# A slot table of token numbers in place of scattered rows in a fused attention and expert kernel

## What was changed

The slot table holds one word for each slot, the number of its token, with zeros for empty slots. The numbers are scattered to it, 24 of the 64 scatters ahead of group 0 and 40 at places in groups 0 and 1, without rows of tokens. An expert tile loads its 128 numbers and GpSimd gathers the rows of `xn_scratch` by them. The results go to their slots by plain transfers of SyncE, and an output tile gathers the rows of both slots of its tokens by two indirect transfers of GpSimd. The zeroing of rows (eight stores of 1156.5 KB) is left out. The expert weights load in groups 0 and 1, the experts begin at 2.2 groups in place of 3, and the output tiles are spread over the stretch behind them. The last eight output tiles lie closer together, use further PSUM banks, and add up on VectorE in another order.

```diff
 # first phase, GpSimd
-            nc.gpsimd.memset(zeros, 0.0).then_inc(zeros_ready, 1)
-            nc.gpsimd.iota(m["token_row"][:], [[2 * P, TILES], [1, 2]], base=0, channel_multiplier=2)
...
+            nc.gpsimd.iota(m["tokens"][:], [[P, TILES]], base=0, channel_multiplier=1)
+            nc.gpsimd.iota(empty[:], [[0, MOE_TILES]], base=0, channel_multiplier=0).then_inc(empty_ready, 1)
+            pool.wait_ge(empty_ready, 1)
+            pool.dma_start(slots_dram.rearrange("(p k) c -> p (k c)", p=P), empty[:]).then_inc(m["emptied"], 16)
...
-                    pool.dma_start(slots_dram.rearrange("(i j p) c -> p i j c", p=P, j=ZERO_TILES)[:, bass.ds(n, 1)],
-                                   zeros.rearrange("p (o j) c -> p o j c", o=1)).then_inc(zeroed, 16)
 # places
-FIRST_MOE = 3
-SPREAD_FROM = 12
+IDS_RING = 8
+EARLY_SCATTERS = 24
+SPREAD_FROM = 11
+FIRST_EXPERT = 2.2 * GROUP_COUNT
-FIRST_OUT = GROUP_COUNT * FIRST_MOE + GAP * (MOE_TILES + 3)
+FIRST_OUT = FIRST_EXPERT + GAP * (MOE_TILES + 3)
 OUT_GAP = (GROUP_COUNT * (GROUPS - 0.4) - FIRST_OUT) / (TILES - LAST_OUT)
-               for t, v in enumerate((12, 9, 6, 3, 0, -2, -4, -6), TILES - LAST_OUT)}}
+               for t, v in enumerate((12, 9.5, 7, 4.5, 0, -1.1, -2.2, -3.3), TILES - LAST_OUT)}}
+SCATTER = {2 + 9 * i // 4: i + EARLY_SCATTERS for i in range(2 * TILES - EARLY_SCATTERS)}
 # SyncE
-            def load_rows(k):
-                wait(sp, scattered[k % 2], 64 * (k // 2))
-                for which in range(2):
-                    sp.dma_start(rows[:, k % 2, :, which, :C], rows_view[k]).then_inc(rows_loaded[k % 2], 16)
-            def load_slot(k):
-                r = k % MOE_RING
-                wait(sp, y_sent[r], 16 * (k // MOE_RING))
-                sp.dma_start(x_in[:, r], slot_view[k]).then_inc(x_loaded[r], 16)
+            def load_ids(k):
+                if k == 0:
+                    sp.wait_ge(scattered, 16 * 2 * TILES)
+                wait(sp, x_turned, k - IDS_RING + 1)
+                sp.dma_start(ids[:, k % IDS_RING], slot_view[k]).then_inc(ids_loaded[k % IDS_RING], 16)
+            def send(k):
+                sp.wait_ge(y_copied, k + 1)
+                sp.dma_start(y_view[k], y_out[:, k % MOE_RING]).then_inc(y_sent[k % MOE_RING], 16)
-                    if n < FIRST_MOE and s % 4 == 1 and (n, s) != (FIRST_MOE - 1, 9):
-                        load_expert(sp, a, 3 * n + s // 4, w_moe[:, 3 * n + s // 4], w_loaded)
+                    if n < 2 and s % 3 == 1:
+                        load_expert(sp, a, 4 * n + s // 3, w_moe[:, 4 * n + s // 3], w_loaded)
 # GpSimd
-            def scatter(k):
-                wait(pool, scattered[k % 2], 64 * (k // 2))
-                nc.gpsimd.tensor_copy(rows[:, k % 2, :, :, C:].bitcast(U32).rearrange("p j w o -> p j (w o)"),
-                                      m["token_row"][:, 2 * k:2 * k + 2, :]).then_inc(ids_ready, 1)
-                pool.wait_ge(ids_ready, k + 1)
-                pool.wait_ge(rows_loaded[k % 2], 32 * (k // 2 + 1))
-                for j in range(2):
-                    for which in range(2):
...
+            def scatter(i):
+                t, which = i // 2, i % 2
+                nc.gpsimd.indirect_dma_start(
+                    slots_dram, bass.IndirectOffsetOnAxis(ap=m["slot"][:, which, t:t + 1], axis=0),
+                    m["tokens"][:, t:t + 1], None).then_inc(scattered, 16)
+            def gather(k):
                 r = k % MOE_RING
-                wait_alone(pool, y_copied, k + 1, m["passed"])
+                wait_alone(pool, ids_loaded[k % IDS_RING], 16 * (k // IDS_RING + 1), m["passed"])
+                wait(pool, x_turned, k - MOE_RING + 1)
                 nc.gpsimd.indirect_dma_start(
-                    y_dram, bass.IndirectOffsetOnAxis(ap=x_in[:, r, C:].bitcast(U32), axis=0),
-                    y_out[:, r], None).then_inc(y_sent[r], 16)
+                    x_in[:, r], None, xn_dram,
+                    bass.IndirectOffsetOnAxis(ap=ids[:, k % IDS_RING, :], axis=0)).then_inc(x_loaded[r], 16)
+            def gather_rows(t):
...
+                wait(pool, two_ready, t - OUT_RING + 1)
+                wait(pool, first_ready, t - OUT_RING + 1)
+                for which in range(2):
+                    nc.gpsimd.indirect_dma_start(
+                        y_in[:, r, which], None, y_dram,
+                        bass.IndirectOffsetOnAxis(ap=m["slot"][:, which, t:t + 1], axis=0)).then_inc(y_loaded[r], 16)
             values(0)
+            for i in range(EARLY_SCATTERS):
+                scatter(i)
 # VectorE, the last eight output tiles: expert part and bias first, attention last
+            def add_heads(t):
+                r = t % OUT_RING
+                dve.wait_ge(projected, t + 1)
+                dve.wait_ge(two_ready, t + 1)
...
+                nc.vector.tensor_tensor(result[:, r], out_banks[t][:, C:], two[:, r], ALU.add).then_inc(result_ready, 1)
```

More of the change, by code:

```diff
@@ L154, in project_phase @@
             "part0_ready rest_ready part1_ready part2_ready v_in_psum v_ready")
-        zeros = m["zeros"]
-        spare = sb("spare", [P, MOE_TILES], U32)
-        zeros_ready, zeroed, spare_ready = semaphores(nc, stack, "zeros_ready zeroed spare_ready")
+        empty = sb("empty", [P, MOE_TILES], U32)
+        ones_ready, empty_ready = semaphores(nc, stack, "ones_ready empty_ready")
         x_loaded = m["x_loaded"]
@@ L321, in _ @@
             rounds(pool, body)
-            pool.wait_ge(zeroed, 16 * NSUP)
+            pool.wait_ge(m["emptied"], 16)
         @block.tensor
@@ L561 @@
           for n in range(GROUPS) for s in range(NS) for h in range(HG)]
-EXPERTS_PER_GROUP = 8
-GAP = GROUP_COUNT / EXPERTS_PER_GROUP
+FIRST_EXPERT = 2.2 * GROUP_COUNT
+GAP = GROUP_COUNT / 8
 LAST_OUT = 8
@@ L575, in expert_slots @@
 def expert_slots(after):
-    return {slot_at(GROUP_COUNT * FIRST_MOE + GAP * (k + after)): k for k in range(MOE_TILES)}
-FIRST_OUT = GROUP_COUNT * FIRST_MOE + GAP * (MOE_TILES + 3)
+    return {slot_at(FIRST_EXPERT + GAP * (k + after)): k for k in range(MOE_TILES)}
+FIRST_OUT = FIRST_EXPERT + GAP * (MOE_TILES + 3)
 OUT_GAP = (GROUP_COUNT * (GROUPS - 0.4) - FIRST_OUT) / (TILES - LAST_OUT)
@@ L587, in out_slots @@
             **{slot_at(GROUP_COUNT * GROUPS - 120 * v + 100 * last): t
-               for t, v in enumerate((12, 9, 6, 3, 0, -2, -4, -6), TILES - LAST_OUT)}}
-SLOT_LOAD, X_TURN, X_COPY = expert_slots(-1.3), expert_slots(0), expert_slots(0.05)
-UP = [expert_slots(v) for v in (0.3, 0.48, 0.66, 0.84)]
+               for t, v in enumerate((12, 9.5, 7, 4.5, 0, -1.1, -2.2, -3.3), TILES - LAST_OUT)}}
+SCATTER = {2 + 9 * i // 4: i + EARLY_SCATTERS for i in range(2 * TILES - EARLY_SCATTERS)}
+IDS_LOAD, GATHER, X_TURN, X_COPY = expert_slots(-1.8), expert_slots(-1.1), expert_slots(0), expert_slots(0.05)
+UP = [expert_slots(v) for v in (0.36, 0.52, 0.68, 0.84)]
 GATE, SILU, INNER = expert_slots(0.88), expert_slots(1), expert_slots(1.12)
@@ L595 @@
 Y_COPY, SEND = expert_slots(1.95), expert_slots(2.1)
-OUT_LOAD, OUT_FIRST, OUT_BIASED, OUT_PRE, OUT_TURN, OUT_HIGH = (out_slots(v) for v in (-9, -1, -1, 1, 0, 0.5))
-OUT_LOW, OUT_PROJECT, OUT_TWO, OUT_RESULT, OUT_STORE = (out_slots(*v) for v in ((1.5, 1), (4.5, 1.7), (6, 2.7), (6.5, 3), (7.5, 4)))
+OUT_LOAD, OUT_GATHER, OUT_FIRST, OUT_BIASED, OUT_PRE = (out_slots(*v) for v in ((-9,), (-7.5, -9), (-1, -2.5), (-1, -2.5), (1, -1.5)))
+OUT_TURN, OUT_HIGH, OUT_LOW, OUT_PROJECT = (out_slots(*v) for v in ((0,), (0.5,), (1.5, 1), (5, 1.7)))
+OUT_TWO, OUT_RESULT, OUT_STORE = (out_slots(*v) for v in ((6.5, -0.5), (7, 2.7), (8, 3.7)))
 def core_phase(nc, m, a, parts_dram, xn_dram, slots_dram, attn_dram, y_dram, out):
@@ L613, in core_phase @@
         heads_t = sb("heads_t", [P, 2, 4, GC])
-        rows = sb("rows", [P, 2, 2, 2, ROW])
-        x_in, y_out = sb("slot_in", [P, MOE_RING, ROW]), sb("slot_out", [P, MOE_RING, C])
+        ids = sb("ids", [P, IDS_RING, 1], U32)
+        x_in, y_out = sb("slot_in", [P, MOE_RING, C]), sb("slot_out", [P, MOE_RING, C])
         xt, ht = sb("sx", [P, 2, KC, P]), sb("sh", [P, 2, KC, P])
@@ L619, in core_phase @@
         ps_x, ps_gu = ps("ps_x", [P, SW]), ps("ps_gu", [P, 2, SW])
-        ps_out = (ps_gu[:, 0], ps_gu[:, 1])
+        out_banks = [ps_gu[:, t % 2] for t in range(TILES - LAST_OUT)] + [
+            ps_gu[:, 0], ps_gu[:, 1], ps_x[:], ps_gu[:, 0], ps_gu[:, 1], ps_x[:], ps_s[:, 0], ps_s[:, 1]]
         a_hi, a_lo = (sb(v, [P, 2, KC, P], F32R) for v in ("a_hi", "a_lo"))
@@ L626, in core_phase @@
         (x_turned, x_copied, gu_done, gate_ready, silu_ready, inner_ready, h_turned, h_copied, y_done, y_copied,
-         ids_ready, w_loaded) = semaphores(
+         scattered, w_loaded) = semaphores(
             nc, stack, "x_turned x_copied gu_done gate_ready silu_ready inner_ready h_turned h_copied y_done y_copied "
-            "ids_ready experts_loaded")
+            "scattered experts_loaded")
```

(82 more changed lines are left out.)

28 lines of the change are left out of this document (6 added, 22 removed).

## The computation

```python
# x: (4, 1024, 256) float32; 16 heads of 16; 8 experts, 256 -> 256 -> 256, two for each token
xn = layernorm(x)
q, k, v = split_heads(xn @ Wq + bq), split_heads(xn @ Wk + bk), split_heads(xn @ Wv + bv)
scores = where(causal, einsum('bhqd,bhkd->bhqk', q, k) * scale, -inf)
attn = einsum('bhqk,bhkd->bhqd', softmax(scores), v) @ Wo + bo
topk_logits, selected = top_k(xn @ Wr, 2)
router_probs = softmax(topk_logits)
for e in range(8):
    w_e = where(selected == e, router_probs, 0.0).sum(axis=-1, keepdims=True)
    g, u = clip(silu(xn @ Wg[e]), -7, 7), xn @ Wu[e]
    ffn += ((g * u) @ Wd[e]) * w_e
out = x + attn + ffn
```

## Where the time went without the edit

| | before |
|---|---|
| median of three executions | 1057.55 us |
| profiled execution, its own time | 1060.0 us |
| its span | 1058.3 us |
| TensorE busy | 871.6 us (82%) |
| VectorE, ScalarE, GpSimd busy | 625.6, 532.0, 356.8 us |
| DMA | 125.07 MB, 110949 packets |
| 500 to 600 us (experts and attention) | TensorE 94.95, VectorE 59.88, ScalarE 56.56, GpSimd 23.22 us busy |
| 900 to 1000 us (outputs and attention) | TensorE 90.16, VectorE 67.89, ScalarE 66.14, GpSimd 48.98 us busy |
| 1030 to 1058 us (tail) | TensorE 13.62, GpSimd 12.31 us busy |

### One profiled run, no edit

One profiled execution on the slowest core, in us unless ns is written; L12 is line 12 of the kernel. 1 busy time (PEld: TensorE's weight loads), 2 busy tenths in 40 slices (PEclk: granted clock), 3 DMA queues, 4 the chain that ended last, 5 costly groups with the idle time before them and its releaser, 6 DMA issues.

```text
span 1058.3 us, 17031 instructions
## 1 busy us (share of the span) xinstructions
PE 871.6 (82%) x5074; PEld 472.0 (45%) x5074; DVE 625.6 (59%) x1895; ACT 532.0 (50%) x1238; POOL 356.8 (34%) x460
## 2 busy tenths in 40 slices
PE   0787907878494999999999999999999997989874
PEld 0677701222121455555555555555555543444333
DVE  4766658766272565655656565656566566777322
ACT  1344500346261555565555555555556565666662
POOL 5344510365553122212121212222221224445553
PEclk9988955699695999999999999999999999999997
DMA  5577895768785616161523426161616126754442
GB/s 176 183 254 231 282 158 81 115 192 190 200 198 159 87 41 96 41 105 46 87 60 64 78 56 91 41 105 42 95 41 106 46 58 129 171 147 130 121 148 75
DMA packets 110949, 125.07 MB, mean 118 GB/s; under 512 B 30224, under 2 KB 87824, under 8 KB 110864
## 3 DMA queue, kind: packets, MB, share of 16 engines
q1 hardware_dynamic: 97680, 92.49, 41.4%
q0 software_dynamic: 8960, 27.34, 8.4%
q10 hardware_dynamic: 4224, 4.19, 1.2%
HBM read 71.35 MB, written 52.24 MB: 117 GB/s over the span
## 4 chain that ended last, share of the span: by engine, by line
PE 54%; DMA 10%; DVE 6%; ACT 5%; issue 5%; POOL 3%; SPq 1%; POOLq 0%; DVEq 0%; ACTq 0%
PE ps_gu L1088 12%; PE ps_o L1070 11%; PE ps_s L1056 9%; PE ps_ring L1030 8%; PE ps_gu L1103 7%; DMA slots_scratch<-rows,slot 3%; DMA rows<-xn_scratch 3%; ACT prob L902 3%; PE ps_gu L1133 3%; POOL slots_scratch L776 2%; DVE masked_out L923 2%; DMA we<-heads_scratch 2%; PE ps_ring L1040 2%; PE ps_x L1097 1%; PE ps_x L1080 1%
## 5 line engine op out<-in xcount | busy, mean ns | idle before, releaser
L902 ACT ACTIVATE prob<-ps_s 128x512 f32<-128x512 f32 (+3 forms) x768 | 366.6, 493 | 360.8 <-PE ps_s L1056 356.2
L923 DVE CUSTOM_DVE_ANT_0 masked_out<-ps_ring,mask_b 128x256 bf16<-128x256 f32 (+3 forms) x512 | 234.1, 489 | 158.4 <-PE ps_ring L1030 147.9
L1056 PE MATMUL ps_s<-q_stack,k_stack 99*128 99x512 bf16 (+3 forms) x768 | 258.1, 340 | 19.5 <-ACT prob L902 12.4
L1030 PE MATMUL ps_ring<-k_stack,q_stack 96*128 96x512 bf16 (+3 forms) x768 | 241.8, 350 | 24.4 <-PEq L372 11.3
L921 DVE TENSOR_REDUCE neg_max<-ps_ring 128x1 f32<-128x512 f32 x256 | 170.8, 689 | 75.3 <-PE ps_ring L1030 69.4
L1070 PE MATMUL ps_o<-prob,v_ext 128*32 128x512 f32 (+3 forms) x1536 | 169.4, 515 | 34.0 <-POOL prob L823 33.6
L1088 PE MATMUL ps_gu<-we,sx 128*128 x576 | 171.8, 387 | 14.5 <-ACT sx L848 14.5
L783 POOL DMA_INDIRECT y_scratch<-slot_out,slot_in x72 | 70.6, 980 | 262.2 <-ACT slot_out L865 238.3
L823 POOL TENSOR_SCALAR_AFFINE_SELECT prob<-prob 128x512 f32<-128x512 f32 x128 | 80.6, 634 | 225.2 <-ACT prob L902 224.7
L1056 PEld LDWEIGHTS ps_s<-q_stack,k_stack 99*128 99x128 bf16 x768 | 75.2, 99 | 132.7 <-ACT prob L902 86.5
L1030 PEld LDWEIGHTS ps_ring<-k_stack,q_stack 96*128 96x128 bf16 x768 | 72.4, 100 | 115.3 <-DVE neg_max L921 31.4
(11 more groups left out here) (132 smaller groups left out, 1014.5 us busy)
## 6 DMA issues: line engine op xcount, KB each, us to landing
parts_scratch<-part SPq DMA_DIRECT2D x96, 128.0 KB, 2.8
q_stack<-parts_scratch SPq DMA_DIRECT2D x96, 128.0 KB, 6.0
k_stack<-parts_scratch SPq DMA_DIRECT2D x96, 128.0 KB, 6.6
slots_scratch<-we POOLq DMA_DIRECT2D x8, 1156.5 KB, 8.0
slot_in<-slots_scratch SPq DMA_DIRECT2D x72, 128.5 KB, 2.2
rows<-xn_scratch SPq DMA_DIRECT2D x32, 256.0 KB
we<-y_scratch SPq DMA_DIRECT2D x32, 256.0 KB, 3.0
we<-in_x SPq DMA_DIRECT2D x8, 512.0 KB, 4.7
```

Of the source, the lines that this page charges most:

```text
L902: nc.scalar.activation(prob[:, s % P_SETS, h, :w], ps_s[:, U % S_BANKS, :w], ACT.Exp, scale=SCALE).then_inc(exp_done, 1)
L923: last = nc.vector.tensor_tensor_reduce(masked_out[:, slot, w * r:w * (r + 1)], src[:, r], m["mask_b"][:, SW - w:], -1.0, -MASKED, ALU.add ...
L1030: last = nc.tensor.matmul(ps_ring[:, slot, w * r:w * (r + 1)], q_stack[:PR, n % STACKS, h + r, P * j:P * (j + 1)], k_stack[:PR, n % STACKS ...
L1056: nc.tensor.matmul(ps_s[:, U % S_BANKS, :w], k_stack[:SR, n % STACKS, h, P * i:P * (i + 1)], q_stack[:SR, n % STACKS, h, first:first + w], ...
```

## Expected

GpSimd was taken to bound the early groups, TensorE the expert groups and last stretch. 1057.5 - 76 + 22 + 3 - 4 - 3 gave about 1000 us, put at 1003 for clock or weights; range 986 to 1022.

## Timing with the edit

Run time went up by 0.56%.

The changed kernel took 1064.24 us (median of 11 executions, 1059.52 to 1067.82) against 1059.17 us for the kernel before in the same rounds (median of 11). The ratio is 1.0056, with a 95% interval of 1.0031 to 1.0082: about half a per cent slower, where 1003 us had been forecast. The profiled execution took 1067.49 us, its span 1065.8 us.

A forecast was written before the change was run, and what follows sets the result against it.

The forecast's parts named there:

- The early groups: Attention groups before the experts: 2.2 groups of 38 us, 84 us, in place of 3 of 53.4, 160; 76 us less.
- the hold: Attention groups 0 to 2: GpSimd sets the pace through its waits; TensorE's weighted sums waited 33.6 us for the mask.
- The first phase: Before group 0: without the 9.25 MB of zeros, about 3 us less.
- the tail: End of the kernel: a shorter tail gives about 4 us.
- a cheap scatter that waits for nothing: One-word scatters replace row scatters; 24 of them fall in the 30 us before group 0 where GpSimd is idle.
- a colder clock: Early groups: a colder clock or expert weights loading in two groups move the likeliest case from about 1000 to 1003 us.
- The nine groups with experts: Expert stretch: bound by TensorE, 95 of 100 us busy, so length is kept; GpSimd's gather replaces its send one for one.
- The outputs: Last stretch: grows from 4 to 4.8 groups, 22 us more, plus 3 us for the extra gathers.
- the gathers: Last stretch: 64 extra gathers load GpSimd, half busy there; 3 us allowed.
- 0.8 of a group more of attention: Last stretch: TensorE work at about 27 us of attention a group, so 22 us more.
- The rival on the slow side: Both stretches: GpSimd and transfers stay late, early and last groups at 50 us, about 1070 us; slower had chance 0.03.
- the sum of the forecast: Whole kernel: 1057.5 - 76 + 22 + 3 - 4 - 3 = about 1000 us.

## Afterwards

### Why the prediction was wrong

**What held.** The kernel was to take 1003 us, 54 less than before. The early groups, attention with loads and scatters of token rows, were said to be held by GpSimd: it waits for rows and landings, the masks stand behind it, and TensorE's weighted sums behind the masks. In the changed kernel TensorE no longer waits for a mask there, and one such group took 36.9 us instead of 53.4, though GpSimd had 28 us of work in it, nearly the 30 us of before; so its waits were the hold and not its work. Without the hold a group was to take 38 us and 2.2 of them 84 us. With the scatters left out altogether (the expert tiles then gather fixed rows) this stretch took 84.7 us, but its group of attention alone 35.6 us: the sum came out closer than its working, which is luck in part. The first phase came out as said (-3.7 us measured, -3 forecast), and the tail gave more (-7.7, -4). Three other terms ate the gain.

**The main cause: scatters of single words.** The prediction took a scatter of one word as a cheap scatter that waits for nothing, and put what its writes do to other transfers at nothing. It costs GpSimd the same 0.97 us as one of 1028 bytes, but with it some packets of the other queues take microseconds. Between 185 and 300 us, their packets of 1 KB took 115 ns on average and up to 4.15 us, those of 2 KB up to 5.7 us; SyncE was held at its issues (9.16 us for one expert weight), the maxima of the next group went out late, and from 250 to 300 us TensorE worked 29.66 us in 50, at a granted clock of 0.78. The early stretch took 116.4 us in place of 84. In one run nothing but the record was changed, 16 words instead of one: the kernel then took 1040.3 us instead of 1064.24, the stretch 86.6 us, the 1 KB packets 56 ns, and the granted clock of 250 to 300 us was 0.93. Without any scatter it took 1033.7 us, the stretch 84.7 us. The expert weights, which the prediction suspected (with a colder clock it put 3 us aside for them), were pressed into two groups in both runs as well, so alone they don't make the stall. Whether the writes of one word would make it without them was not run; a load of maxima landed in 12.01 us instead of 1.9 behind the first 24 scatters, before any weight was issued. Why one word does this stays open: that a write covers only part of a line of memory, that many writes fall into the same line, or that all fall into a table of 36 KB was not told apart, since a record of 16 words (64 bytes) changes all three. Even without scatters the kernel stays above the 1022 us that the range allowed; the other two misses are real.

The Trainium skill, page "DMA: Bandwidth & Descriptors", section "Back-pressure in remote DMA", says that stalled writes also stall the other queues of the DMA engine that makes them. It says so of transfers between cores, and these are writes to DRAM; the trace fits it in kind, with packets of other queues at up to 5.7 us, but shows no stalled write as such: the scatters' own packets are recorded at 15 ns before group 0 and at 31 ns on average behind it. The same page of the Trainium skill, section "Why small descriptors are slow (HBM only)", charges small transfers by the packet and the descriptor. The run with 16 words has as many scatters and records and took 24 us less, so a charge by number is not what this case shows.

**The experts were taken to keep their length.** "The nine groups with experts are bound by TensorE and keep their length" failed: the stretch grew from 520.7 to 535.9 us, a group from 57.3 to 58.6 us, with the same 54.5 us of TensorE work at full clock. Beginning at 2.2 in place of 3 groups puts each expert tile at another step of the group, and the four projection matmuls were moved too. At the new places TensorE idled about 1.3 us more in a group, some of it ahead of a transposition whose input VectorE had not finished. With the experts at 2.25 groups, the matmuls at their old places and the numbers of the tiles loaded early, the stretch was 520.9 us. With early numbers alone it stayed 535.2 us, so the transfers were not the cause at the place that the change chose. With the experts at 2.25 groups alone it was 544.8 us, and with the matmuls put back as well 548.6 us, since there rows came late. So it takes the old places and early numbers together; which share the four matmuls have was not told apart, for no run has the other two edits without them. Busy at 95% is a measure of work and says nothing of what an order of that work adds.

**The outputs were undersized twice.** Instead of 25 us more this stretch took 47.3 us more (168.6 to 215.9). First, the gathers were allowed 3 us. They are issued only some 3 to 6 us ahead of ScalarE's use and take 2.7 to 5.9 us to land, behind an issue of two times 0.95 us, and ScalarE's exponentials stand behind the wait. Issued earlier, with nothing else changed, the stretch took 204.0 us and the kernel 1051.37 us: 9 to 12 us of the 47, since the stretch varies from 213 to 216 us between runs that leave it alone. Secondly, 0.8 of a group more of attention was priced at 27 us for a group, called its TensorE work. No row gives that number, and the prediction itself had 33.6 us of TensorE work for a group of attention in the early stretch. Without scatters such a group has 32.4 us of TensorE work at full clock and takes 35.6 us; 0.8 of it is 28.5 us instead of 22 (an estimate, since in this stretch attention runs beside the outputs). That leaves 7 to 10 us of the 47.3 open. Two candidates were isolated by no run: GpSimd's 64 further instructions, and the granted clock of the stretch, 0.90 in the changed kernel and 0.93 with the early gathers against 0.97 before.

**The account.** The three misses are 32 us early, 15 us in the experts and 22 us in the outputs, together 70 us, less 4 us by which first phase and tail did better. That is the way from the sum of the forecast, 58 us less, to a span 7.5 us longer (1058.3 to 1065.8 us). The rival on the slow side said that 40 scatters among the masks, the weights and 64 more gathers would keep GpSimd and the transfers late in both stretches, for about 1070 us. It named the right stretches and, with the late transfers, half of the mechanism: the scatters did harm by their writes and not by standing among the masks. That its total lies near 1064 is in part luck, for it had the outputs at 240 us (4.8 groups of 50, measured 215.9) and nothing for the experts. All three remedies in one kernel were not run. Their single effects on the ratio of 1.0056 (to 0.9834 with records of 16 words, to 0.9921 with the old places and early numbers, to 0.9934 with the early gathers) add up to 0.048, which would give about 1014 us, an estimate that holds only if they don't overlap.

### What to carry to other kernels

Price a scatter by what its writes do to the other queues, not by its bytes: a table of single words in DRAM was the dearest part of a change that moved 26 MB less, 30 us against a kernel without scatters, and records of 64 bytes took 24 of them away. When work is moved to another phase of a repeated schedule, the idle time of the bounding engine has to be expected to change though its work does not. Starting a stage earlier is not gained whole: the work that it no longer overlaps takes its full time elsewhere, here 35.6 us for a group of attention, and it should be priced by one measured group (32.4 us of TensorE work), not by a guessed share of a mixed stretch.

### What the hardware did that was not expected

- Scatters of 128 single words, recorded at 15 ns for a packet of eight and with the DMA engines 2% busy from 170 to 180 us, were followed by an 8 KB load that took 12.01 us to land, where 1.9 us is its median; with 16-word records none of these loads took over 2.4 us. The recorded time of a packet was no measure of what the write cost others.
- Records 16 times as large were cheaper for the whole: 1 KB packets of other queues at 56 ns instead of 115 ns on average, and a kernel of 1040.3 us instead of 1064.24 us.
- The slow transfers showed at the issuing engine: SyncE's issue of one 256 KB load took up to 9.16 us, where the median with 16-word records is 0.47 to 0.49 us and the longest 3.49 us, and all that stands behind it in SyncE's order went late.
